# FFN's hidden layer in one piece of 1024 columns, with the PSUM banks exchanged

**Profiler page.** How to read it: one execution, slowest core, us unless ns; L and a number is a source line. 1 busy time by engine, 2 the same in 40 slices (tenths; PEclk the granted TensorE clock), 3 DMA queues, 4 the chain that set the end, 5 groups by cost and what they waited for, 6 DMA issues and landing times. The chain is left out here.

```text
span 344.5 us, 6938 instructions
## 1 busy us (share of the span) xinstructions
PE 318.0 (92%) x1758; PEld 260.1 (76%) x1758; DVE 290.9 (84%) x851; ACT 236.0 (69%) x563; POOL 200.4 (58%) x385
## 2 busy tenths in 40 slices
PE   8999999999999879998998979999887899999995
PEld 8887888888788757787887768787764476777774
DVE  2799968898589999696899998996898999999874
ACT  2368986956657768558478587665546888888881
POOL 3168965456657658555577576555552984544331
PEclk9999999999999999999999999999999899999999
DMA  8897000000000000000000000000000000000001
GB/s 287 308 334 326 0 1 2 0 0 3 1 2 1 0 3 2 2 1 0 0 0 1 0 0 1 2 0 2 1 0 0 3 30 34 30 2 28 33 30 61
DMA packets 5310, 13.19 MB, mean 38 GB/s; under 512 B 672, under 2 KB 672, under 8 KB 4896
## 3 DMA queue, kind: packets, MB, share of 16 engines
q1 hardware_dynamic: 4160, 10.88, 8.6%
q10 hardware_dynamic: 1120, 1.98, 1.5%
HBM read 10.76 MB, written 2.10 MB: 37 GB/s over the span
## 5 line engine op out<-in xcount | busy, mean ns | idle before, releaser
L291 DVE BATCH_NORM_STATS2 stats<-S 128x6 f32<-128x256 f32 (+1 forms) x112 | 42.1, 417 | 9.4 <-DMA S<-ctx 3.5
L342 PE MATMUL ps_mid<-XT,wt 128*128 128x256 f32 x192 | 45.8, 382 | 3.4 <-ACT XT L353 3.4
L342 PE MATMUL ps_low<-V,PR 128*128 128x257 f32 x192 | 46.0, 382 | 1.4 <-DVE PR L861 1.4
L342 PE MATMUL ps_mid<-XT,KT 128*128 128x256 f32 x192 | 45.5, 380 | 0.3 <-ACT XT L353 0.3
L342 PE MATMUL ps_low<-wn,GT 128*128 128x256 f32 x192 | 45.2, 379 | 0.0
L342 PEld LDWEIGHTS ps_low<-V,PR 128*128 128x128 f32 x192 | 36.1, 190 | 7.6 <-DVE PR L861 1.8
L318 ACT ACTIVATE XH<-S,lnm_ab 128x256 f32<-128x256 f32 x48 | 26.2, 596 | 21.7 <-POOL lnm_ab L312 21.7
L342 PEld LDWEIGHTS ps_mid<-XT,wt 128*128 128x128 f32 x192 | 34.6, 190 | 8.0 <-ACT GT L637 2.9
L342 PEld LDWEIGHTS ps_low<-wn,GT 128*128 128x128 f32 x192 | 36.4, 190 | 4.9
L307 POOL TENSOR_TENSOR lnp_ab<-lnp_mv,mhalf 128x2 f32<-128x2 f32 x24 | 16.7, 695 | 37.9 <-DVE lnp_mv L299 37.9
L309 POOL TENSOR_TENSOR lnm_ab<-lnm_mv,mhalf 128x2 f32<-128x2 f32 x24 | 17.4, 723 | 36.7 <-DVE lnm_mv L299 36.7
(11 more groups left out here) (124 smaller groups left out, 700.7 us busy)
## 6 DMA issues: line engine op xcount, KB each, us to landing
S<-ctx SPq DMA_DIRECT2D x8, 256.0 KB, 4.2
X<-x SPq DMA_DIRECT2D x8, 256.0 KB, 3.6
out<-X SPq DMA_DIRECT2D x8, 256.0 KB, 2.0
rowv<-rows SPq DMA_DIRECT2D x1, 1920.0 KB, 10.5
wf<-w_fc_t SPq DMA_DIRECT2D x1, 1024.0 KB, 12.1
wf<-w_proj_t SPq DMA_DIRECT2D x1, 1024.0 KB, 14.4
wt<-w_tr ACTq DMA_DIRECT2D x1, 512.0 KB, 4.3
wn<-w_nat ACTq DMA_DIRECT2D x1, 512.0 KB, 5.5
```

The costliest lines, as they stand in the source:

```text
L291: dve.bn_stats(ln.st[:, at, j, 0:6], tiles[:, j]).then_inc(ln.stats_done, 1)
L342: last = pe.matmul(dst(m), lhs_t[:, c, m * P:(m + 1) * P], rhs[:, c, 0:n], start=(c == 0), stop=(c == 1))
```

**Old kernel.**

| | us |
|---|---|
| median of 3 runs | 346.77 (346.55 to 347.35) |
| the profiled execution | 346.39 |
| its span, first to last instruction | 344.5 |
| PE busy | 318.0 (92%) |
| DVE busy | 290.9 (84%) |
| ACT busy | 236.0 (69%) |
| POOL busy | 200.4 (58%) |

**Computes.**

```python
x = x + L0_xcond_ref(...)                       # three rounds of slot attention, 8 batch rows
x = x + L0_ffn_ref(_layernorm(x), W_fc, ln_w, ln_b, W_proj)

def L0_ffn_ref(x, W_fc, ln_w, ln_b, W_proj):    # d = 256, h = 1024
    h = einsum('btd,hd->bth', x, absmean(W_fc)) # absmean: weights to -1, 0, 1
    h = gelu(h)
    h = layernorm(h, ln_w, ln_b)                # over the 1024 units
    return einsum('bth,dh->btd', h, absmean(W_proj))
```

**Change tried.** The 1024 units of a block are no longer handled in two halves, and the tiles are exchanged. fc writes both halves into the double banks `ps_low[rt]`, and waits once, for the GELU of block r-2. One GELU reads both banks; one sum comes out of it, so that gneg is a multiplication by -1/H. One centre and one square take 1024 columns each. hidden_t writes its transposes into the two single banks `ps_mid[h]`, and each half waits until low_half of the block before has read that bank. The semaphores count by ones. As fc's first use of `ps_low` has to wait for the last reads of the W2 products, the blocks 0 and 1 are called a step later (`FFN_STEP = STEPS + 2`).

```diff
-        FFN_STEP = STEPS + 1
+        FFN_STEP = STEPS + 2
...
-            def gelu_half(r, rt, h):
-                act.wait_ge(f1_ready, 2 * r + (h + 1))
+            def gelu(r, rt):
+                act.wait_ge(f1_ready, 2 * r + 2)
                 if not early(r):
-                    act.wait_ge(gc_done, 2 * r - 2)
-                act.activation(Gf[:, rt, h * HALF:(h + 1) * HALF], ps_mid[h][:], ACT.Gelu,
-                               accum_out=gsum[:, rt, h:h + 1]).then_inc(gelu_done, 1)
...
+                    act.wait_ge(gc_done, r - 1)
+                act.activation(Gf[:, rt], ps_low[rt][:].rearrange("p h n -> p (h n)"), ACT.Gelu,
+                               accum_out=gsum[:, rt:rt + 1]).then_inc(gelu_done, 1)
...
-                act.activation(GTh[:, rt, 4 * h:4 * h + 4].rearrange("p t k -> p (t k)"), ps_low[rt][:, h],
+                act.activation(GTh[:, rt, 4 * h:4 * h + 4].rearrange("p t k -> p (t k)"), ps_mid[h][:],
...
-                for h in range(2):
-                    dve.scalar_tensor_tensor(out=GC[:, rt, h * HALF:(h + 1) * HALF],
-                                             in0=Gf[:, rt, h * HALF:(h + 1) * HALF], scalar=gneg[:, rt:rt + 1],
-                                             in1=rowv[:, ROW_LNW + h * HALF:ROW_LNW + (h + 1) * HALF],
-                                             op0=ALU.add, op1=ALU.mult).then_inc(gc_done, 1)
+                dve.scalar_tensor_tensor(out=GC[:, rt], in0=Gf[:, rt], scalar=gneg[:, rt:rt + 1],
+                                         in1=rowv[:, ROW_LNW:ROW_LNW + H],
+                                         op0=ALU.add, op1=ALU.mult).then_inc(gc_done, 1)
...
             def fc(b, u, r, rt):
                 if rt == 0:
                     pe.wait_ge(xtl_ready, b + 1)
+                if early(r):
+                    pe.wait_ge(low_read, 2 * (T_FFN - 1 + r) + 2 * RING)
+                    pe.wait_ge(lnb_copied, 3)
+                else:
+                    pe.wait_ge(gelu_done, r - 1)
...
+            def hidden_t(r, rt):
+                pe.wait_ge(gc_done, r + 1)
                 for h in range(2):
                     if isinstance(r, int) and r == 0:
                         pe.wait_ge(mid_read, 2 * T_FFN + 2 * RING)
                     else:
...
+                        pe.wait_ge(gtl_ready, 2 * r + (h - 1))
                     for k in range(4):
-                        last = pe.transpose(ps_low[rt][:, h, k * P:(k + 1) * P],
+                        last = pe.transpose(ps_mid[h][:, k * P:(k + 1) * P],
                                             GC[:, rt, (4 * h + k) * P:(4 * h + k + 1) * P], ident[:])
                     last.then_inc(tg_ready, 1)
```

More of the change, by code:

```diff
@@ L132, in halves @@
             return vf[:, at:at + n // 2].bitcast(F16)
-        gsum = sb("gsum", [2, 2])
-        qsum = sb("qsum", [2, 2])
+        gsum = sb("gsum", [2])
+        qsum = sb("qsum", [2])
         gneg = sb("gneg", [2])
@@ L417, in rstd_g @@
                     pool.wait_ge(o_done, r - 1)
-                pool.wait_ge(sq_done, 2 * r + 2)
+                pool.wait_ge(sq_done, r + 1)
                 pool.sem_inc(pool_held, 1)
-                pool.tensor_scalar(grstd[:, rt, 0:1], qsum[:, rt, 0:1], qsum[:, rt, 1:2], H * LN_EPS,
-                                   ALU.add, ALU.add).then_inc(g_chain, 1)
+                pool.tensor_scalar(grstd[:, rt, 0:1], qsum[:, rt:rt + 1], 1.0, H * LN_EPS,
+                                   ALU.mult, ALU.add).then_inc(g_chain, 1)
                 pool.wait_ge(g_chain, 2 * r + 1)
@@ L549, in copy_high, with square @@
                 act.activation(XTh[:, u].rearrange("p c k -> p (c k)"), ps_t[0][:], ACT.Copy).then_inc(xth_ready, 1)
[L551 to L552 removed]
+            def gelu(r, rt):
+                act.wait_ge(f1_ready, 2 * r + 2)
                 if not early(r):
[L554 to L558 removed]
+                    act.wait_ge(gc_done, r - 1)
+                act.activation(Gf[:, rt], ps_low[rt][:].rearrange("p h n -> p (h n)"), ACT.Gelu,
+                               accum_out=gsum[:, rt:rt + 1]).then_inc(gelu_done, 1)
+            def square(r, rt):
                 act.wait_ge(gneg_ready, r + 1)
@@ L561, in square_half @@
                     act.wait_ge(grstd_ready, r - 1)
-                act.activation(flat(XH, 2 * rt + h), Gf[:, rt, h * HALF:(h + 1) * HALF], ACT.Square, bias=gneg[:, rt:rt + 1],
-                               accum_out=qsum[:, rt, h:h + 1]).then_inc(sq_done, 1)
+                act.activation(XH[:, 2 * rt:2 * rt + 2].rearrange("p b j d -> p (b j d)"), Gf[:, rt], ACT.Square,
+                               bias=gneg[:, rt:rt + 1], accum_out=qsum[:, rt:rt + 1]).then_inc(sq_done, 1)
             def high_half(r, rt, h):
@@ L579, in ffn @@
                     high_half(r - 1, 1 - rt, 1)
-                square_half(r, rt, 0)
-                square_half(r, rt, 1)
+                square(r, rt)
                 if rt == 0 and (last is None or last < B - 1):
@@ L770, in centre @@
             def centre(r, rt):
-                dve.wait_ge(gelu_done, 2 * r + 2)
+                dve.wait_ge(gelu_done, r + 1)
                 if not early(r):
-                    dve.wait_ge(sq_done, 2 * r - 2)
-                dve.tensor_scalar(gneg[:, rt:rt + 1], gsum[:, rt, 0:1], gsum[:, rt, 1:2], -1.0 / H,
-                                  ALU.add, ALU.mult).then_inc(gneg_ready, 1)
+                    dve.wait_ge(sq_done, r - 1)
+                dve.tensor_scalar(gneg[:, rt:rt + 1], gsum[:, rt:rt + 1], -1.0 / H, None, ALU.mult)\
+                   .then_inc(gneg_ready, 1)
                 if not early(r):
@@ L1030, in fc @@
                     pe.wait_ge(xtl_ready, b + 1)
+                if early(r):
[3 more added lines that the diff above has]
+                    pe.wait_ge(gelu_done, r - 1)
+                for h in range(2):
+                    parts = [(c, part) for c in range(C2) for part in (XTh, XTl)]
+                    for k, (c, part) in enumerate(parts):
+                        last = pe.matmul(ps_low[rt][:, h], part[:, u, c, rt * P:(rt + 1) * P],
+                                         WfT[:, c, h * HALF:(h + 1) * HALF], start=(k == 0), stop=(k == 3))
+                    last.then_inc(f1_ready, 1)
+            def hidden_t(r, rt):
+                pe.wait_ge(gc_done, r + 1)
                 for h in range(2):
```

5 lines of the change are left out of this document (2 added, 3 removed).

**Predicted.** PE and DVE were taken to share the bound (37.41 and 36.65 busy of 38.57 us). Steady part -0.93, entry +0.2, drain +0.4 gave -0.33 on the profiled 346.39: 346.1, or 346.4 at the median 0.38 higher; range 345.4 to 348.0.

**Outcome.** About level: a run takes 0.39% less time than it did.

The changed kernel takes 346.04 us (median of 20 runs, 345.62 to 346.61); the kernel before, timed beside it, 347.81 (20 runs, 346.0 to 348.88). The ratio is 0.9961, with an interval of 0.9948 to 0.9975: faster, by more than the 0.2% that a measurement of this kernel can tell. Forecast were 346.4 and "within 0.2%". The profiled execution took 345.62. Four single executions at a far lower granted clock are left out of every figure in this document: 547.83 us of the kernel before (0.558), 352.45 of e2 (0.94), 414.08 of e6 (0.754) and 1639.29 of e9 (0.191).

The account below looks back on a forecast made before the run.

Parts of the forecast that it names:

- The steady part: Four batch rows from block 5's to block 13's product: 37.64 against 38.57 us, -0.93 (bounds 0 and -1.85).
- the longer GELU: One GELU of 1024 columns in odd blocks makes gneg 0.44 us later a batch row (bounds 0.30 and 0.60).
- the port: Odd centre meets 0.38 us of POOL's add and pays 0.18 instead of 0.62: 0.44 earlier a batch row.
- the rival of the whole overlap: Odd centre waits for all 0.38 us left of POOL's add: four batch rows only -0.13, total 347.2; chance 0.10.
- The prediction's ring: Chain of waits from one odd block's product to the next, setting the pace: 9.55 us, forecast 9.41.
- the rival of PE without waits: POOL's add ends before odd centre starts, pace near PE's 9.18: four batch rows -1.77, total 345.6; chance 0.28.
- The prediction's 9.18 for PE alone: What PE needs for a batch row with no wait: two blocks of 4.34 plus 0.5 for transposes of X.
- The entry: Way into the FFN up to batch row 2's transposes of X: +0.2 us (bounds -0.3 and +1.5).
- a sign of being wrong: hidden_t waiting for low_half in the loop; the forecast had it cost nothing, with 0.05 us to spare.
- The rival of POOL ahead of DVE: POOL's add starts before apply_f's second half at batch row 2, X transposes 1.3 later: +1.2, 348.0; chance 0.19.
- The drain: Kernel's end: last hidden_t's second half waits for block 14's low_half, proj follows later: +0.4 us (bounds 0.1 and 0.6).
- The rival's test: Sign of the changed kernel's proj of block 0 running at half speed: +1.4 us, total 348.2; chance 0.07.

Follow-up runs that it names:

- e2: Kernel before with POOL's add (L438) cut from 512 columns to 1, so the result is not the reference's: 345.82 us median.
- e6: Changed kernel with GELU in two halves of 512 columns again, each begun when its half of the product is there: 346.02 us median.
- e9: Kernel before with idle products on TensorE on the way into the FFN and POOL's add ahead of rstd_g: 347.36 us median.
- e4: Changed kernel with POOL's add (L438) put ahead of rstd_g of the same block: 345.49 us median.
- e1: Kernel before once more, with no edit: 347.8 us median.
- e5: Kernel before with 20 idle products in TensorE's three idle stretches on the way into the FFN: 346.01 us median.
- e7: Changed kernel with the transposes of the last block alone into the double bank ps_low[0]: 345.54 us median.
- e8: Changed kernel with FFN_STEP as before (STEPS + 1): 346.86 us median.
- e12: Changed kernel with POOL's add ahead of rstd_g and centre in two instructions of 512 columns: 349.08 us median.

**Why the prediction came near, and where it failed.**

**The steady part** was sized well: -1.13 (38.57 to 37.44) against -0.93, within its bounds. Its terms came out at +0.34 for the longer GELU (product to centre 3.33 instead of 2.99; 0.44 was said, and 0.43 it is between after and e6), -0.13 for centre (1.28 instead of 1.41) and -0.52 for the port (0.10 instead of 0.62; -0.44 was said). The port's price is the overlap less 0.20 at every odd centre read: 0.29 of overlap cost 0.10, 0.72 cost 0.52 (e6), and at block 3, below, 1.09 cost 0.89. So the rival of the whole overlap fell. The prediction's ring would then take 9.55 + 0.34 - 0.13 - 0.52 = 9.24, and three of the four batch rows came near it (9.28, 9.33, 9.28, after a first one of 9.55).

The argument against the rival of PE without waits, that DVE is hardly lighter, was wrong: 36.65 went to 33.41, of which centre gives about 3 (14.54 and 11.35 within the stretch) and gneg 0.5 (1.7 and 1.2). Yet 9.28 isn't PE's own pace. Timeline of e4 ahead of block 5, PE and DVE:

```profile
280.47 1.04 PE L1047 MATMUL ps_mid<-ident,KT 128*128 128x128 f32 x8
280.54 0.73 DVE L758 TENSOR_SCALAR PR<-X,lnf_mv,lnf_ab 128x256 f32<-128x256 f32 x2
281.34 0.64 PE L334 MATMUL ps_t<-ident,PR 128*128 128x128 f32 x4
```

Here the transposes of X begin 0.87 after hidden_t, and odd product to odd product (3 to 5) is 9.17. In the timeline of after above, apply_f begins later against hidden_t, the transposes follow its end by 0.05 and begin 0.97 after hidden_t (300.38 - 299.41): 0.1 a batch row is still a wait for DVE. The profile shows none, as the modelled end of hidden_t covers it. In after, e2 and e4 alike, the result that stands ahead of apply_f starts 2.06 behind its proj (298.00 - 295.94 in after), in e2 with 0.26 of idle time put down to proj. Low_half and apply_f follow it, then the transposes of X, so PE and DVE wait for each other in turn and the ring goes round in 9.28. The prediction's 9.18 for PE alone held, and its expectation that the transposes of X still wait a little for apply_f as well.

**The entry** was put at +0.2 and measured +0.04 at product 3. But it went on into block 3, which lay between the entry and the four batch rows of my sum and in neither. Timeline of after:

```profile
276.92 1.26 POOL L438 TENSOR_TENSOR X<-X,lnb_out 128x512 f32<-128x512 f32 x1
277.09 2.17 DVE L777 SCALAR_TENSOR_TENSOR KT<-KT,gneg,rowv 128x1024 f32<-128x1024 f32 x1
```

The add started 0.17 ahead of centre, 0.89 were lost, and product 5 came 0.56 late. That is the term that the sum left out. Behind it hidden_t waited 0.32 for low_half (280.31), which the prediction had named as a sign of being wrong; the transposes of X after it had to wait for apply_f until 281.49 anyway. The rival of POOL ahead of DVE thus had the right mechanism but a block too early; apply_f of batch row 2 got by at 270.73, the add at 271.50.

**The drain** was right: +0.39 from product 15 to proj 14 (6.38 to 6.77) against +0.4. Terms as measured: 0.04 + 0.52 - 1.13 + 0.01 + 0.39 = -0.17. The sum of -0.33 came so near because a gain that was put 0.20 too small, an entry put 0.16 too dear and a loss of 0.52 that was left out partly cancel.

**The step that failed** is the first line of the sum: that the profiled execution, 0.38 under the median of three, is the kernel before. None of the three was of the slower group; beside the changed kernel, the median was 347.81. So "within 0.2%" missed (the change is 0.39% faster), and that 346.4 lies only 0.36 from 346.04 is luck in part. The profile showed half speed at the one place where it cost nothing, and I priced the clock as a danger of the changed kernel alone. e1 shows the same kernel with half speed on proj of block 0 and 1.29 lost at the end, and e5 that with TensorE kept busy on the way in it runs at 346.01. The rival's test, a clock under 1.00 after 272.5, was the right one, on the wrong kernel.

How much of the 1.77 the change earns by itself stays open between three readings: nothing (346.04 against e5), 0.17 (the profiles), and some 0.6 at equal clock, as the 7 executions of before at 1.00 took 346.3 to 346.68 (median 346.6) and the 9 of after at 0.999 to 1.00 took 345.62 to 346.12 (345.95). By the last reading the clock makes some 1.2, and the idle products of e5 gain 0.5 that the clock doesn't explain; no profile shows where.

**Why the changed kernel escapes** was partly shown: in e7's profile it has half speed too (0.50 from 268 to 271) and product 3 still at 16.14, as in after at 1.00, since DVE is late there. In e6, with GELU in halves, half speed stands from 266 to 269, and product 3 is 1.17 later than in after, but the next odd centre then meets less of the add (1.48 instead of 2.17), and most of it is given back. With the early entry of e8 it doesn't escape, so the later step is likely part of the reason. Whether these cases cover all its executions stays open.

**What to carry to other kernels.**

Before a sum is made against a profile, ask whether it stands for the median: look for stretches at a lower granted clock, and ask what they would cost a few microseconds later. Where two engines contend for a port, it counts not only how much they overlap but which begins first; one long instruction on the critical engine can let the other one wait, where two short ones let it in between. When a tile's bank is exchanged, look at the first and the last use: here the last one cost 0.5 and was to be had back by giving it another bank (e7); entering a step earlier, with the first use waiting for the bank, cost 0.8, but with half speed in front of that wait (e8). And an engine that shows as busy throughout can still wait: compare the distance between its groups with a place where nothing holds them (9.28 and 9.17 here).

**What the runs showed of the hardware.**

Half speed fell at different places of the same kernel: 0.50 at 267 to 268 in the one profile, from 272 in the other. The Trainium skill ("TensorE: Matmul & The Clock Gate", What's actually happening) says that the gate counts on its own, independent of the kernel's start; the two profiles agree.

A two-input centre and POOL's add excluded each other by order. With the add first, centre lost the overlap less 0.20. With centre first and in one piece, the add was 0.60 longer for 0.74 of overlap (e4), and centre not at all. With centre in two pieces, the add got in between, and centre lost 1.02 (e12). The Trainium skill ("SBUF — State Buffer", Who interferes with whom) says that issue order decides who blocks; these rows agree, but for the 0.14 to 0.20 of the overlap that came free each time.
